# Routing in groups inside four attentions, and the first attention as a pipeline over seven tiles

### Which function is being tuned?

```python
# x: (32, 64, 256); tokens are independent of each other in the expert stage
x = x + tanh(g_xattn[0]) * L0_xattn(layernorm(x), ctx)   # linear attention with 16 heads:
#   q, k = elu+1 maps of x@Wq.T and ctx@Wk.T; gate = sigmoid(x@Wg.T + bg)
#   attn = q @ (k.T v) / (q @ sum(k) + eps); out = (attn * gate) @ Wo.T
x = x + tanh(g_ffn[0]) * L0_ffn(layernorm(x))
#   top_logits, top_idx = top_k(xf @ w_gate, 2); weights = softmax(top_logits)
#   out = sum over the two experts: weight * ((silu(x@w0[e]) * (x@w1[e])) @ wo[e])
...   # layers 1 and 2 likewise, with other attentions and hidden sizes 512 and 176
x = x + tanh(g_xattn[3]) * L3_xattn(layernorm(x), ctx, ctx)
x = x + tanh(g_ffn[3]) * (routed experts weighted by softmax over all 8, plus one shared expert)
```

### What does the change do?

The routing is cut into six groups of 4, 4, 4, 2, 1 and 1 tiles. `pick`, `rank` and `settle` run for each group inside the attention, one step behind the logits, and the scatters of a group are issued by GpSimd in the attention's later steps; only tile 15 is sent from the expert stage. Each expert has a region of 2,048 rows in `slot_x` and `slot_y` of its own, so that slots are known without the later tiles' counts; the expert stage reads the row of each slot tile from a table. Both tensors are blanked once, by ScalarE's queue in the first attention. The first attention's loop handles seven tiles in a step, with two or three copies of buffers, and loads its inputs in another order. Constant rows for layers 2 and 3 move from `rows` to the attention weights' buffer.

```diff
+REGION = B * L
+SLOT_ROWS = E * REGION + E * P
+ROUTE = ((0, 4), (4, 4), (8, 4), (12, 2), (14, 1), (15, 1))
+SENDS = {4: (0, 1), 5: (2, 3), 8: (4, 5), 9: (6, 7), 12: (8, 9), 13: (10, 11), 14: (12, 13), 15: (14,)}
...
-        slot_x = nc.dram_tensor("slot_x", (SLOT_TILES * P, D), F32, kind="Internal").ap()
-        slot_y = nc.dram_tensor("slot_y", (SLOT_TILES * P, D), F32, kind="Internal").ap()
+        slot_x = nc.dram_tensor("slot_x", (SLOT_ROWS, D), F32, kind="Internal").ap()
+        slot_y = nc.dram_tensor("slot_y", (SLOT_ROWS, D), F32, kind="Internal").ap()
...
 # attention0
-            xn, xT = carve(D), carve(KC, P)
-            xo, xoT = carve(D), carve(KC, P)
-            cT = carve(KC, P)
+            xn, xT = carve(2, D), carve(2, KC, P)
+            xo, xoT = carve(2, D), carve(KC, P)
+            cT = carve(2, KC, P)
...
+            qT, e_gate = carve(3, KC, P), carve(3, KC, P)
+            state = carve(2, 2, KC, 2 * P)
+            divisor, attn = carve(KC, P), carve(2, KC, P)
...
 # SyncE
+                    load_w(wq, "wq0")
+                    load_w(wg, "wg0")
+                    load_ctx(0)
+                    load_w(wkv, "wkv0")
+                    sp.dma_start(x[:, 2:6, :], d["x"][:, 2:6, :]).then_inc(x_more_in.up(), 16)
...
-                    sp.dma_start(x[:, 2:T, :], d["x"][:, 2:T, :]).then_inc(x_rest_in.up(), 16)
+                    sp.dma_start(x[:, 6:T, :], d["x"][:, 6:T, :]).then_inc(x_rest_in.up(), 16)
...
-                    n = SLOT_TILES // 3
-                    for j in range(3):
-                        sp.dma_start(slot_x[j * n * P:(j + 1) * n * P].rearrange("(t p) d -> p t d", p=P),
-                                     zeros.unsqueeze(1).to_broadcast([P, n, D])).then_inc(zeros_out.up(), 16)
+                    load_ctx(1)
                     load_ffn(sp, layer)
...
 # TensorE, one step
-                    def body(i, times, qkv, norm):
-                        if qkv:
-                            project(i + 1, times)
-                        project_out(i, times)
-                        if qkv:
-                            sum_state(i + 1, times)
-                        if norm:
-                            turn_in(i + 2, times)
-                        turn_out(i, times)
-                        if qkv:
-                            read_state(i + 1, times)
-                        route_out(i, times)
...
+                    def body(i):
+                        if there(i - 3):
+                            route_out(i - 3)
+                        if there(i + 2):
+                            project(i + 2)
+                        if there(i + 1):
+                            sum_state(i + 1)
+                        if there(i):
+                            read_state(i)
+                        if there(i + 3):
+                            turn_in(i + 3)
+                        if there(i - 1):
+                            project_out(i - 1)
+                        if there(i - 2):
+                            turn_out(i - 2)
...
 # ScalarE, step i
+                    def blank_slots(j):
+                        for slot in (slot_x, slot_y):
+                            act.dma_start(slot[0:E * REGION].rearrange("(e c p) d -> c p e d", e=E, p=P)[j],
+                                          zeros.unsqueeze(1).to_broadcast([P, E, D])).then_inc(zeros_out[j // 4].up(), 16)
...
 # every attention: TensorE ahead of a tile's logits, VectorE ahead of and behind taking them, GpSimd
+                        rank_before(pe, j, OUT)
...
+                        settle_before(dve, j, OUT)
                         nc.vector.tensor_copy(logits[:, j, :], ps[:, OUT, 0:E]).then_inc(tile_done.up(), 1)
+                        pick_behind(dve, j)
...
+                        for t in SENDS.get(i - 3, ()):
+                            send(pool, t, layer, saved)
...
-        def route(layer):
...
+        def pick(dve, k):
+            o, n = ROUTE[k]
+            dve.wait_ge(tile_done.sem, tile_done.at(o + n))
+            for t in range(n):
+                last = nc.vector.max(top[:, o + t, :], logits[:, o + t, :])
+            route_then(dve, last)
+            for t in range(n):
+                last = nc.vector.max_index(index8[:, t, :], top[:, o + t, :], logits[:, o + t, :])
...
+        def rank(pe, k, bank):
+            for t in range(n):
+                nc.tensor.matmul(ps[:, bank, E * (1 + t):E * (1 + n)], ones[:] if t else before[:], flat[:, 0:E * (n - t)],
+                                 start=(t == 0), stop=(t == n - 1), skip_group_check=True)
+            for t in range(n):
+                mm = nc.tensor.matmul(ps[:, bank, 5 * E:6 * E], ones[:], chosen[:, t], start=(t == 0), stop=(t == n - 1))
...
+        def settle(dve, k, bank):      # slots from ranks, counts so far and the expert's region
...
+        def send(pool, t, layer, kept=None):
+            if kept:
+                pool.wait_ge(kept.sem, kept.at(t + 1))
+                pool.wait_ge(slots_made.sem, slots_made.at(k + 1))
...
+            for a in range(TOP):
+                nc.gpsimd.indirect_dma_start(
+                    slot_x, bass.IndirectOffsetOnAxis(ap=slots[:, a, t:t + 1], axis=0), xn2[:, t, :], None
+                ).then_inc(scattered.up(), 16)
...
+        def tile_tables(dve):          # 13 VectorE instructions: tile_row and tile_expert
...
 # feed_forward, SyncE and ScalarE for each slot tile
+                        at = sp.value_load(tile_row[0:1, c:c + 1], min_val=0, max_val=SLOT_ROWS - P)
-                        sp.dma_start(xs[c % 2], slot_x[bass.ds((2 * i + c) * P, P), :]).then_inc(slot_in[c % 2].sem, 16)
+                        sp.dma_start(xs[c % 2], slot_x[bass.ds(at, P), :]).then_inc(slot_in[c % 2].sem, 16)
...
+                        at = act.value_load(tile_row[0:1, c:c + 1], min_val=0, max_val=SLOT_ROWS - P)
-                        act.dma_start(slot_y[bass.ds((2 * i + c) * P, P), :], y[c % 2]).then_inc(slot_out[c % 2].sem, 16)
+                        act.dma_start(slot_y[bass.ds(at, P), :], y[c % 2]).then_inc(slot_out[c % 2].sem, 16)
...
 # feed_forward, VectorE: before its first tile, or in layer 3 within the shared expert's step 3
+                        if first and c == 3:
+                            if shared:
+                                tile_tables(dve)
+                            weights(dve)
+                    if first:
+                        gaps(dve)
+                        if not shared:
+                            tile_tables(dve)
...
             attention()
-            route(layer)
             if layer == 3:
-                feed_forward(layer, shared=True)
-            feed_forward(layer)
+                feed_forward(layer, first=True, shared=True)
+            feed_forward(layer, first=layer != 3)
```

More of the change, by code:

```diff
@@ L301, in flat, with there, over_bodies @@
                 return t.rearrange("p k t -> p (k t)")
[L303 to L307, removed]
+            def there(j):
+                return 0 <= j < T
+            def over_bodies(body):
+                for i in range(-4, T + 3):
+                    body(i)
             with nc.Block() as block:
@@ L413, in turn_out @@
[L413 to L418, removed]
+                        mm.then_inc(out_made.up(), 1)
+                    def turn_out(j):
+                        pe.wait_ge(norm_out.done.sem, norm_out.done.at(j + 1))
+                        pe.wait_ge(xT_ready.sem, xT_ready.at(min(T, j + 6)))
+                        pe.wait_ge(turned_out.sem, turned_out.at(j))
+                        turn(pe, xo[:, j % 2], X, D).then_inc(turned.up(), 1)
@@ new lines, in blank_slots, with body @@
+                    def blank_slots(j):
+                        for slot in (slot_x, slot_y):
+                            act.dma_start(slot[0:E * REGION].rearrange("(e c p) d -> c p e d", e=E, p=P)[j],
+                                          zeros.unsqueeze(1).to_broadcast([P, E, D])).then_inc(zeros_out[j // 4].up(), 16)
+                    act.wait_ge(blank.sem, blank.at(1))
+                    def body(i):
+                        if there(i + 2):
+                            exps(i + 2)
+                        if there(i + 3):
+                            take_in(i + 3)
+                        if there(i - 2):
+                            take_turned_out(i - 2)
+                        if there(i):
+                            blank_slots(i)
+                        if i == T - 4:
+                            for slot in (slot_x, slot_y):
+                                act.dma_start(slot[E * REGION:SLOT_ROWS].rearrange("(t p) d -> p t d", p=P),
+                                              zeros.unsqueeze(1).to_broadcast([P, E, D])).then_inc(zeros_out[3].up(), 16)
@@ L506, in low_of_k @@
+                    def low_of_k(j):
                         dve.wait_ge(projected.sem, projected.at(j + 1))
[L507 to L512 removed]
@@ new lines, in body @@
+                    def body(i):
```

(141 more changed lines are left out.)

467 lines of the change are left out of this document (194 added, 273 removed).

### What does the profiler show before the change?

How to read it: one execution, slowest core, us unless ns; L and a number is a source line. 1 busy time by engine, 2 the same in 40 slices (tenths; PEclk the granted TensorE clock), 3 DMA queues, 4 the chain that set the end, 5 groups by cost and what they waited for, 6 DMA issues and landing times. The chain is left out here.

```text
span 2107.1 us, 26182 instructions
## 1 busy us (share of the span) xinstructions
PE 1478.7 (70%) x7785; PEld 995.4 (47%) x7785; DVE 957.7 (45%) x2563; ACT 519.4 (25%) x1304; POOL 541.8 (26%) x762
## 2 busy tenths in 40 slices
PE   2878841936788887339999443089588888869990
PEld 2666631723555554216666432056356555646650
DVE  1454550325676666301111277222277777643223
ACT  0111110412444444202222000023233333211330
POOL 0111115046565552240000344500111112032005
PEclk7777765966999999669999656589788888769995
DMA  7111112522222221221111510233500000011334
GB/s 274 38 50 38 38 35 97 146 66 89 90 90 90 88 91 56 74 82 46 45 46 38 170 30 20 72 88 91 164 18 21 18 24 21 3 48 43 88 88 130
DMA packets 118197, 149.83 MB, mean 71 GB/s; under 512 B 15696, under 2 KB 102704, under 8 KB 117808
## 3 DMA queue, kind: packets, MB, share of 16 engines
q1 hardware_dynamic: 81648, 93.60, 14.6%
q0 software_dynamic: 12288, 33.57, 5.0%
q10 hardware_dynamic: 24128, 20.98, 2.9%
HBM read 97.11 MB, written 50.99 MB: 70 GB/s over the span
## 5 line engine op out<-in xcount | busy, mean ns | idle before, releaser
L245 PE MATMUL ps<-ident,work 128*128 128x128 f32 x536 | 124.5, 321 | 339.4 <-DMA work<-slot_x 159.3
L1959 PE MATMUL ps<-ffn_w,work 128*128 (+1 forms) x908 | 337.7, 505 | 3.3 <-issue 2.3
L245 PEld LDWEIGHTS ps<-ident,work 128*128 128x128 f32 x536 | 66.2, 154 | 400.8 <-issue 251.8
L237 POOL TENSOR_TENSOR work<-work,half 128x1 f32<-128x1 f32 x144 | 79.6, 562 | 597.0 <-DVE work L226 531.7
L1978 PE MATMUL ps<-ffn_w,work 128*128 (+3 forms) x798 | 216.0, 390 | 0.2 <-ACT work L2012 0.2
L2066 DVE TENSOR_TENSOR work<-work,ps 128x176 f32<-128x176 f32 (+3 forms) x172 | 72.7, 423 | 309.4 <-ACT work L2005 309.4
L1959 PEld LDWEIGHTS ps<-ffn_w,work 128*128 128x128 f32 x908 | 163.4, 195 | 97.0 <-issue 67.5
L942 ACT ACTIVATE ffn_w<-ps 128x512 f32<-128x512 f32 x256 | 147.3, 598 | 173.2 <-PE ps L845 162.2
L2061 DVE COPY work<-ps 128x256 f32<-128x256 f32 x172 | 72.8, 423 | 256.7 <-PE ps L245 256.7
L1033 DVE TENSOR_REDUCE work<-ps 128x4 f32<-128x1024 f32 (+1 forms) x160 | 156.5, 996 | 62.3 <-PE ps L832 60.8
L2005 ACT ACTIVATE work<-ps 128x176 f32<-128x176 f32 (+3 forms) x172 | 66.4, 386 | 452.2 <-PE ps L1959 451.8
(11 more groups left out here) (232 smaller groups left out, 2426.0 us busy)
## 6 DMA issues: line engine op xcount, KB each, us to landing
work<-slot_x SPq DMA_DIRECT2D x156, 128.0 KB, 2.2
slot_y<-work ACTq DMA_DIRECT2D x156, 128.0 KB, 2.4
work<-qk_parts SPq DMA_DIRECT2D x128, 96.0 KB
ffn_w<-in_up SPq DMA_DIRECT2D x16, 512.0 KB, 3.7
ffn_w<-in_down SPq DMA_DIRECT2D x56, 128.0 KB, 3.4
qk_parts<-work SPq DMA_DIRECT2D x16, 384.0 KB, 3.0
ffn_w<-in_up SPq DMA_DIRECT2D x2, 2816.0 KB, 14.0
slot_x<-ffn_w SPq DMA_DIRECT2D x3, 1664.0 KB, 14.8
```

The lines of the kernel that those rows point to most:

```text
L237: nc.gpsimd.tensor_tensor(stats["rstd"], stats["var"], half[:], ALU.pow).then_inc(norm.rstd.up(times), 1)
L245: mm = nc.tensor.transpose(ps[:, bank, at + k * P:at + (k + 1) * P], src[:, k * P:(k + 1) * P], ident[:])
L1959: mm = nc.tensor.matmul(ps[:, bank, 0:n], xT[u][:, k, :], w, start=(k == 0), stop=(k == KC - 1))
```

### How long did it take before?

| what | value |
|---|---|
| time, median of 3 runs | 2104.13 us (2101.84 to 2107.25) |
| the profiled execution's own time | 2108.96 us |
| its span in the trace | 2107.1 us |
| TensorE matmul busy | 1478.7 us (70%) |
| VectorE busy | 957.7 us (45%) |
| GpSimd busy | 541.8 us (26%) |
| ScalarE busy | 519.4 us (25%) |
| bytes moved by DMA | 149.83 MB |

### Did it help?

New time over old: 0.9493, so faster.

The changed kernel takes 1997.45 us, the median of 4 runs (1991.46 to 2003.60), against 2103.91 us before: a ratio of 0.9493 with a 95% interval of 0.9461 to 0.9525, so 106 us less. The profiled execution took 2003.60 us with a span of 2001.8 us, 105.3 us under the span before.

What follows compares the result with a forecast made beforehand. It took the tensor engine's waits for rows of slot_x, 159.3 us in five waits, as the main limit. Terms 43 + 31 + 20 + 10 + 40 - 13 = 131 us turned 2104 into 1973 us, range 1925 to 2030.

Steps and rivals of the forecast that it cites:

- The borders: Between an attention and its expert stage: 14 us against 57 with routing of 15 tiles moved out; layers 0 and 1 save 43 each.
- layer 1: Its border saves 43 us, less about 12 for VectorE chains and 30 scatters inside a busy attention: 31 in the sum.
- The first attention: Pipelining tiles recovers about 50 of roughly 70 us of idle TensorE, paying about 10 for rank products, filling and draining: 40 saved.
- What routing costs inside an attention: Moved routing inside later attentions: about 12 us in layer 1 for VectorE chains and 30 scatters.
- layer 2: Fourteen scatters still stand behind the last lane group and eight between groups, so about 20 us saved.
- layer 3: The shared expert already covers the scatter; only routing shrinks, about 10 us saved.
- The additions: Row reads into registers for expert tiles' loads and stores, about 8 us over 156 tiles; blanking 35.7 MB, about 5 us.
- layer 0's border: Between layer 0's attention and expert stage, 14 us in place of 57: 43 us saved.

### Why was the prediction right in its sum and wrong in two terms?

The main cause of the 106 us is the border between an attention and its expert stage: 203.6 us in four layers before, 73.8 after, because routing and scatter of 15 tiles no longer stand in it. Putting all scatters back into the borders, with the routing left inside the attentions, took the kernel from 1997 to 2059 us; putting the routing back as well, as six chains in a row, took it to 2103 us, the time before the change, although that kernel kept the whole pipeline; its borders were 78 us in layers 0 to 2, longer than the 60 to 65 before, with six short chains in them in place of one long one. The pipeline of the first attention alone, in the kernel before, took it to 2031 us.

**The borders.** Forecast were 43 us saved in each of the first two layers, from a border of 57 us to one of 14 with two scatters left in it. Measured were 40.0, 46.0, 37.0 and 6.8 us in the four layers, from borders of 60 to 65 us to borders of 19 to 23 in layers 0 to 2. The saving held; the rest was larger than thought, as eight scatters in layers 0 and 2 and four in layer 1 still started behind the last logits.

**The first attention.** Forecast were 40 us, from idle time of TensorE recovered by overlap. Measured were 61.2, so this term was too small, and for a reason it did not contain. Before and after, the whole stage, and in it one group of 16 products that reads the state (windows of TensorE's rows, and the timeline's line of the group):

```profile
0.00:299.20 299.20, 210.24 (x896) 166.45 (x896) 132.60 (x309) 35.11 (x99) 38.22 (x68) 0.72 0.25 83
206.51:210.02 3.51, 3.51 (x18) 3.51 (x18) 0.00 (x0) 0.00 (x0) 0.00 (x0) 0.53 0.00 0
206.51 3.51 PE L399 MATMUL ps<-work 128*128 128x64 f32 x16 [0.69 <-DVE work L526]
```

```profile
0.00:238.00 238.00, 170.60 (x956) 134.49 (x956) 143.80 (x405) 35.05 (x99) 62.20 (x92) 0.87 0.72 243
85.42:87.42 2.00, 2.00 (x20) 2.00 (x19) 1.58 (x3) 0.00 (x0) 0.60 (x1) 1.00 0.77 201
85.42 2.00 PE L425 MATMUL ps<-work 128*128 128x64 f32 x16
```

TensorE's busy time in this stage fell from 210.2 to 170.6 us although it does 60 matmul instructions more, and its idle time only from 89 to 67 us. The granted clock rose from 0.72 to 0.87 as the mean of the stage, towards 2.4 GHz from the 1.2 GHz at which it had run for long parts of each step: the 16 products that read the state took 3.5 us at a granted clock of 0.53 after a pause of 0.69 us, and 2.0 us at 1.00 where the pipeline put them right behind other products. With the pipelined attention alone in the kernel before, the same 896 instructions were busy for 150.4 us in place of 210.2, at a mean granted clock of 0.90. The Trainium skill, page "TensorE: Matmul & The Clock Gate", Part 1, says that the default state is the throttled one and activity releases it; these traces agree, with those two durations of one and the same group of products. Without any routing inside it the pipelined attention took 207.6 us, 91.6 under the old one: of these the routing chain inside it cost 20.0 us and the scatters 10.4.

**What routing costs inside an attention.** Forecast were 12 us in layer 1 and a border in layer 2 that saves 20 net because scatters still stand in its way; nothing for layer 3. Measured were 18.2, 31.2 and 18.6 us. This is the term that failed, in size and in cause. (For layer 1 alone the miss is not shown: with the store's row a constant, the same attention code took 443.7 us, only 8.6 above the kernel before.) With every scatter moved out, the three attentions kept 51 of these 68 us; with picks, ranks and settles moved out as well, they were within 4 us of their old lengths. In layer 2, where the forecast blamed the scatters, moving them out gave 3.1 us back. What costs is that the group's chain stands in the program order of two engines: products of 8 to 32 columns on TensorE, ahead of the router product that the next logits need, and VectorE's pick and settle. Computing the rank products twice made the kernel 48 us slower, doing the picks twice 20 us; the settle's share was not tried alone.

**The additions.** Eight us were forecast for reading rows into registers; the expert stages grew by 17.2 us, 11.2 of them in the shortest stage. With a constant row for the store, so that ScalarE reads none and the results do not land where they belong, the median distance of two tiles in that stage went from 2.05 back to 1.78 us, but the stage lost only 4.4 us; the remainder was not isolated. Five us were forecast for blanking 35.7 MB. With the pipelined attention alone in the kernel before, and 5 MB blanked, the median step of its loop took 10.4 us; with 35.7 MB blanked and no routing inside it took 10.4 us as well, at a mean DMA share of 0.78 in the stage against 0.34: no cost is seen.

**The sum.** 131 us were forecast, 105.2 is what the stages of the two traces give (the measured medians: 106). By terms, forecast and measured: layer 0's border -43 and -40.0; layer 1 -31 and -27.8 (border -46.0, attention +18.2); layer 2 -20 and -5.8 (-37.0, +31.2); layer 3 -10 and +11.8 (-6.8, +18.6); the first attention -40 and -61.2; additions +13 and +17.8 (expert stages +17.2, end +0.6). Layers 2 and 3 lost 36 us against the forecast, and the first attention gave 21 of them back. That the sum came within 25 us is thus partly luck: two terms were off in opposite directions, each for a reason of its own.

### What carries over to other kernels?

Moving serial work of a border into the stage ahead of it pays by the border's length, but the moved work is not free where it lands: an engine in program order pays for every piece in the middle of its loop, also for pieces that are tiny. Count the moved instructions on each in-order engine and put them where the next handover doesn't wait for them; and if the same work is cut into more pieces, price the pieces anew (256 matmul instructions here for 16 before). When tiles are overlapped, look at the granted clock of the stretch beside its idle share: much of the gain can be the same products running faster (here TensorE's busy time fell by 39.6 us where the stage lost 61.2).

### What did the runs show of the hardware that had not been expected?

- A product of 8 columns is no cheaper than one of 64 at the same clock. In the changed kernel eight instructions of 8 columns in a row took 1.04 us at a granted clock of 1.00 in the second attention, 0.13 us each, and 1.85 us at 0.50 in the fourth, 0.23 us each; their weight loads filled nearly all of it. The 16 instructions of 64 columns in the first attention took 2.0 us at 1.00, 0.125 us each. Windows of the 8-column products alone:

```profile
core 0: us, PE busy (x) PEld busy (x), PEclk, DMA share, GB/s
560.04:561.08 1.04, 1.04 (x8) 0.95 (x8) 1.00 0.17 71
1522.46:1524.31 1.85, 1.85 (x8) 1.76 (x8) 0.50 0.00 0
```

- Reading one row number from memory into a register put 0.67 us (0.70 against 0.03) between a copy and its store on ScalarE's queue. It is charged to no engine's busy time; the trace lists it among the queue's own instructions, the load with 0.28 us and a register operation with 0.15 us (medians of 156).
- 35.7 MB of blanking beside the first attention did not lengthen its step, but 5 MB ahead of a short load in the same queue did hold TensorE up. With the pipelined attention alone, issuing the three blanking transfers took 13.9 us of SyncE's queue; a context load behind them was issued at 45.0 us, TensorE's weight load waited 18.8 us for it, and the first logits came at 85.0 us. In the changed kernel, with the blanking in ScalarE's queue, the same load was issued at 30.5 us, the wait was 4.6 us, and the first logits came at 70.1 us. The Trainium skill, page "DMA: Bandwidth & Descriptors", section "Issuing engines are not separate DMA queues", says that transfers of all engines run on the same 16 DMA engines and interleave, so that a second issuing engine saves only the time to initiate. These traces agree, with 13.9 us of initiating against the 14.5 us by which the load was issued earlier; the changed kernel also loads 0.5 MB of constants less at its start, and the runs don't separate that. Two lines of the pipeline alone, and the wait in the changed kernel:

```profile
16.42 13.85 SPq L335 DMA_DIRECT2D slot_x<-ffn_w  x3
...
44.99 0.43 SPq L317 DMA_DIRECT2D work<-in_ctxT  x1
```

```profile
PEld ps L394 <- DMA work<-in_ctxT: 4.6, 1, 4.6
```

- The second attention took 435.1 and 425.5 us in two kernels with the same code there, and 453.3 and 443.7 us in two others. Why is open, and differences of under 10 us in that stage are not read as effects here.
